# The first block of a recommendation tower looks up its tables in fp32 as they came in, and the low parts are made later, in place

## The chip, the cores and the metric

One core of a Trainium2 chip runs the whole program. The metric is the device time of one launch in microseconds. TensorE multiplies, VectorE and ScalarE work on SBUF and PSUM, GpSimd issues the gathers, and the sync engine's queue (SP) issues all other DMAs.

## The reference

For 2048 samples, 26 embedding rows of 128 numbers are read (one per table), all their dot products with each other and with the sample's dense row are formed, and the result goes through three layers:

```python
e = stack([tbl_f[ids[:, f]] for f in range(26)], axis=1)      # (2048, 26, 128)
sd = einsum('bfd,bd->bf', e, dense)
ss = einsum('bfd,bgd->bfg', e, e); pairs = ss[:, iu, ju]      # i < j
h = concatenate([dense, sd, pairs, dense], axis=1)            # 128 + 351 + 128
h = maximum(h @ W_top1 + b_top1, 0)                           # 512
h = maximum(h @ W_top2 + b_top2, 0)                           # 256
y = h @ W_top3
```

Everything is float32. Ten of the tables have 1000 rows; the kernel pads them to 1024.

## The kernel before, in words

**Tiling.** The samples are cut into 16 tiles of 128, and two tiles make a block, so there are 8 blocks (s = 0 to 7). Sixteen of the 26 tables are gathered row by row by GpSimd (`rows`), 16 gathers for each tile, and turned by TensorE in four groups of four (`turn`). The ten small tables are *looked up* on TensorE instead, two at a time: pair q (0 to 4) holds tables 2q and 2q+1. For a pair, VectorE compares the ids of 256 samples for two tables, which lie in `idb`, with the row numbers in `row_of`, in 8 chunks of 128 table rows (`compare_ids`, line 591), and so makes `onehot`. TensorE multiplies the table's chunks with it into the PSUM bank `lk`, and ScalarE copies `lk` to `eT` (`looked_out`, line 491).

**High and low parts.** A lookup in fp32r uses a table split in two: ScalarE writes the rounded high part twice, once into PSUM (`hi_for_low`, line 482, in the banks `gm` or `mx`) and once into `table_hi` (line 483); VectorE subtracts the PSUM copy from the raw table and gets `table_lo` (line 576). Each chunk then takes two matmuls of 128x128 by 128x256, lines 354 and 356. The raw tables pass through three slots of the tile `weights`, so table 3 can only be loaded once table 0 has been split, and so on; the weights of the layers come into the same slots last.

**A block.** TensorE's order in the loop body is: pair 0, transposes of the previous tile's features (`turn_feats`, line 413), pairs 1 to 3 each with a `turn` behind it, the last pair (`last_pair`), the fourth turn, layer 1 of the previous tile (lines 421, 426), the dot products of the first tile (`gram`, line 403: 128 small matmuls of 27 by 27), two turns, layer 2 of the previous tile (line 436), a turn, `turn_feats` of the first tile, a turn, its layer 1, the second gram, its layer 2. The loop is a hardware loop of 8 passes over one piece of code, with branches for what differs. VectorE and ScalarE run unrolled code in an order written by hand. `features` on VectorE (lines 596 to 613) takes the gram out of PSUM and packs its triangle.

**Differences between blocks.** In block 0, tables 8 and 9 are gathered by GpSimd (`extra`) and turned by TensorE (line 363), not looked up. In blocks 1, 3, 5 and 7 table 9 is gathered, in 2, 4 and 6 it is looked up; table 8 is looked up in all of these. A matmul in fp32, as in the grams and the layers, is two records in the profile where a matmul in fp32r is one, and a transpose is one.

Of the kernel before, what the change touches and what calls it, by code (L numbers as in the profile page):

```python
# [44 lines left out]
def dlrm_tower_kernel(nc, dense_columns, ids, id_columns, tables, W_top1, b_top1, W_top2, b_top2, W_top3, y):  # L45
    fp32 = mybir.dt.float32
# [5 lines left out]
    P = 128  # L52
# [18 lines left out]
    NM = len(LOOKED)  # L71


    NM0 = 8
    PAIRS, PAIRS0 = NM // 2, NM0 // 2
    RAW = 3
# [3 lines left out]
    RAW_AT = (0, 1, 2, 0, 1, 2, 0, 1, 2, 0)  # L80

    LOW_AT = (0, 1, 0, 1, 0, 1, 0, 1, 1, 1)
    RAW_COUNT = [RAW_AT[:j + 1].count(RAW_AT[j]) for j in range(NM)]
    order = slot_order(F)
    assert PAIRS == 5 and PAIRS0 == 4 and ITEMS == 27
# [15 lines left out]
    pair_order = [(0, q) for q in range(PAIRS0)] + [(s, q) for s in range(1, S) for q in MADE]  # L101
# [14 lines left out]
    with ctx:  # L116
# [15 lines left out]
        table_hi = sb("table_hi", [P, NM, VC, D], fp32r)  # L132
        table_lo = sb("table_lo", [P, NM, VC, D], fp32r)
# [8 lines left out]
        weights = sb("weights", [P, RAW * VC * D])  # L142
# [5 lines left out]
        lk = [pb(f"lk{j}", [P, 2, BS]) for j in range(2)]  # L148
# [5 lines left out]
        hi_for_low = [gm[:, :, :].rearrange("p i f -> p (i f)"), mx_banks[:, :, :, :].rearrange("p j m b -> p (j m b)")]  # L154
# [5 lines left out]
        raw_in = [sem(f"raw_in{j}") for j in range(RAW)]  # L160
# [32 lines left out]

        W2 = 2 * VC * D
        assert (ZC + 1) * N1 <= W2 and M1 * N2 <= VC * D
        w1 = weights[0:ZK, 0:ZC * N1].rearrange("p (k n) -> p k n", k=ZC)
        w1s = weights[:, ZC * N1:(ZC + 1) * N1]
        w2 = weights[:, W2:W2 + M1 * N2].rearrange("p (k n) -> p k n", k=M1)
# [3 lines left out]
        extra = [gram_i[:, 0:T * D // SLOT, :].rearrange("p g f -> p (g f)").rearrange("p (i d) -> p i d", i=T), last_rows]  # L202

        def raw_table(j):

            at = VC * D * RAW_AT[j]
            return weights[:, at:at + VC * D]

        def raw_slot_free(eng, j):

            eng.wait_ge(hi_ok, j + 1)
            eng.wait_ge(lo_ok, j + 1)
# [4 lines left out]
        def _(sp):  # L217
            ids_t = ids.rearrange("(p n) f -> p n f", n=N)
            raw_t = [tables[f].rearrange("(p c) d -> p (c d)", c=VC) for f in LOOKED]

            def load_ids(s, q):
                n = pair_at[s, q]
                if n >= 2:

                    before, r = pair_order[n - 2]
                    sp.wait_ge(onehot_ok[r % HOT], VC * made_with(before, r))
# [16 lines left out]
            load_ids(0, 0)  # L243
# [3 lines left out]
            load_ids(0, 1)  # L247
            load_table(2)
            load_dense(0)
            load_dense(1)  # L250
            sp.dma_start(w1d, W_top1[D + Z:D + Z + D, :]).then_inc(w1d_in, 16)
            with nc.allow_non_contiguous_dma(reason="a few hundred words, once"):
# [3 lines left out]
            for j in range(RAW, NM):  # L256
                load_table(j)
                if j == 3:
                    load_ids(0, 2)
                if j == 5:  # L260
                    load_ids(0, 3)
                if j == 8:
                    load_ids(1, 2)

            raw_slot_free(sp, 7)
            sp.dma_start(w1s, W_top1[0:D, :]).then_inc(w1s_in, 16)
            load_ids(1, 0)
            raw_slot_free(sp, 8)
            sp.dma_start(w2, W_top2.rearrange("(k p) n -> p k n", p=P)).then_inc(w2_in, 16)
            raw_slot_free(sp, 9)  # L270
            sp.dma_start(w1, W_top1[D:D + Z, :].rearrange("(k p) n -> p k n", p=ZK)).then_inc(w1_in, 16)
            load_ids(1, 1)
# [428 lines left out]
```

## Time and profile before

| | |
|---|---|
| median of 3 runs | 362.91 us (362.66 to 363.54) |
| the profiled execution's own time | 362.42 us |
| its span | 360.1 us |
| mean granted TensorE clock | 0.976 of full |
| TensorE busy | 325.6 us (90%) |
| VectorE, ScalarE, GpSimd busy | 262.1, 112.9, 254.4 us |

Between the span and the device time lie 2.3 us. Blocks end with layer 2 of their second tile: block 0 at 65.94 us, block 1 at 106.49 us, block 2 at 148.05 us. TensorE is busy all the time from about 50 us on; before that it has gaps.

### The profile page before, as it was taken

Reading aid. Unit: us, or ns where it says so; the run is one execution under the profiler, and the core shown is the slowest. Engines: PE = TensorE matmul, PEld = TensorE weight load, DVE = VectorE, ACT = ScalarE, POOL = GpSimd, SP = SyncE. Lnnn points to the kernel's source line nnn. Section 1 sums busy time; section 2 is a strip of 40 time slices with the busy share of each in tenths; the row PEclk is TensorE's granted clock in tenths of the full one; section 3 lists DMA queues with packets and bytes.
Section 4 is the critical chain, followed back from the end, with each engine's and each line's share of the span. In section 5 each row is a group of like instructions: output and inputs, shape, how many; then the busy total and the mean of one; then the engine's idle time right before and its main releaser. Section 6 shows DMA issues by size and latency. Waiting matters only on the chain.

```text
span 360.1 us, 14167 instructions
## 1 busy us (share of the span) xinstructions
PE 325.6 (90%) x6236; PEld 308.5 (86%) x6236; DVE 262.1 (73%) x500; ACT 112.9 (31%) x221; POOL 254.4 (71%) x275
## 2 busy tenths in 40 slices
PE   0467777999999999999999999999999999999996
PEld 0467767999889989999889989899889998899885
DVE  2999869599757958499767968399766977492221
ACT  2666712123312224123312224033312223023231
POOL 5777777777777777777777777777777777777400
PEclk9996959999999999999999999999999999999999
DMA  7975853334332441333332441334331433322100
GB/s 207 295 248 202 250 147 86 90 80 114 84 94 56 107 117 54 92 80 110 89 91 56 110 117 51 92 83 107 90 89 51 117 91 79 88 53 56 44 0 3
DMA packets 20381, 36.63 MB, mean 102 GB/s; under 512 B 6253, under 2 KB 9197, under 8 KB 20364
## 3 DMA queue, kind: packets, MB, share of 16 engines
q0 software_dynamic: 8576, 17.58, 19.1%
q1 hardware_dynamic: 11788, 18.85, 18.0%
q8 instruction: 7, 0.11, 0.1%
q14 instruction: 10, 0.08, 0.1%
HBM read 36.40 MB, written 0.01 MB: 101 GB/s over the span
## 4 chain that ended last, share of the span: by engine, by line
PE 82%; DVE 9%; ACT 3%; issue 3%; DMA 2%; SPq 0%; DVEq 0%
PE lk L354 17%; PE lk L356 17%; PE gm L403 15%; PE mx L426 13%; PE mx L436 8%; PE tp L391 7%; DVE onehot L591 6%; PE mx L421 4%; DVE table_lo L576 2%; ACT eT L502 2%; DMA idb<-in_id_columns_dram 1%; DMA weights<-in_tbl_dram 1%; PE mx L413 1%; ACT featsT L509 1%; DVE gram_i L596 0%
## 5 line engine op out<-in xcount | busy, mean ns | idle before, releaser
L329 POOL DMA_INDIRECT rows<-in_tbl_dram,ids_sb x256 | 242.3, 946 | 79.5 <-issue 77.1
L591 DVE TENSOR_SCALAR onehot<-idb,row_of 128x513 fp32r<-128x513 int32 x312 | 206.0, 741 | 24.5 <-PE lk L356 18.2
L354 PE MATMUL lk<-onehot,table_hi 128*128 128x256 f32 x592 | 149.7, 292 | 19.4 <-DVE table_lo L576 19.4
L356 PE MATMUL lk<-onehot,table_lo 128*128 128x256 f32 x592 | 145.5, 285 | 0.0
L354 PEld LDWEIGHTS lk<-onehot,table_hi 128*128 128x128 f32 x592 | 114.8, 194 | 20.2 <-issue 20.0
L356 PEld LDWEIGHTS lk<-onehot,table_lo 128*128 128x128 f32 x592 | 114.6, 194 | 0.2
L491 ACT ACTIVATE eT<-lk 128x512 f32<-128x512 f32 x40 | 26.7, 669 | 141.1 <-PE lk L356 135.6
L403 PE MATMUL gm<-eT 128*27 128x27 f32 x4096 | 54.1, 195 | 11.3 <-issue 4.5
L403 PEld LDWEIGHTS gm<-eT 128*27 128x27 f32 x4096 | 44.9, 105 | 20.8 <-issue 17.5
L596 DVE STREAM_TRANSPOSE gram_i<-gm 128x864 f32<-128x864 f32 x16 | 17.3, 1083 | 59.9 <-PE gm L403 59.9
L426 PE MATMUL mx<-featsT,weights 117*128 117x128 f32 x384 | 54.4, 278 | 1.0 <-ACT featsT L509 0.2
L502 ACT ACTIVATE eT<-tp 128x512 f32<-128x512 f32 x64 | 39.1, 625 | 44.4 <-PE tp L391 36.9
L426 PEld LDWEIGHTS mx<-featsT,weights 117*128 117x128 f32 x384 | 48.3, 192 | 2.5 <-ACT featsT L509 2.5
L391 PE MATMUL tp<-ident,rows 128*128 128x128 f32 x256 | 39.0, 283 | 0.0
L391 PEld LDWEIGHTS tp<-ident,rows 128*128 128x128 f32 x256 | 30.7, 145 | 1.3 <-ACT eT L502 0.3
L515 ACT ACTIVATE h1T<-mx,b 128x128 f32<-128x128 f32 x64 | 20.0, 364 | 37.1 <-PE mx L426 37.1
L436 PE MATMUL mx<-weights,h1T 128*128 128x256 f32 x128 | 31.2, 386 | 0.0
L436 PEld LDWEIGHTS mx<-weights,h1T 128*128 128x128 f32 x128 | 23.0, 190 | 3.0 <-ACT h1T L515 0.3
L421 PE MATMUL mx<-dT,weights 128*128 128x128 f32 x128 | 25.1, 277 | 0.0
L421 PEld LDWEIGHTS mx<-dT,weights 128*128 128x128 f32 x128 | 19.6, 193 | 0.0
L621 DVE TENSOR_TENSOR h<-mx,b 128x256 f32<-128x256 f32 x16 | 6.7, 420 | 9.1 <-PE mx L436 9.0
L308 POOL DMA_INDIRECT last_rows<-in_tbl_dram,ids_sb x10 | 9.5, 947 | 3.0 <-issue 3.0
(33 smaller groups left out, 102.8 us busy)
## 6 DMA issues: line engine op xcount, KB each, us to landing
idb<-in_id_columns_dram SPq DMA_DIRECT2D x39, 258.0 KB
weights<-in_tbl_dram SPq DMA_DIRECT2D x10, 512.0 KB, 5.7
rows<-in_tbl_dram,ids_sb POOLq DMA_INDIRECT x256, 2.5
dT<-in_r_dense_features_dram SPq DMA_DIRECT2D x16, 64.0 KB
weights<-in_W_top_dram SPq DMA_DIRECT2D x1, 702.0 KB
weights<-in_W_top_dram SPq DMA_DIRECT2D x1, 512.0 KB
h1T<-in_W_top_dram SPq DMA_DIRECT2D x1, 256.0 KB, 8.7
weights<-in_W_top_dram SPq DMA_DIRECT2D x1, 256.0 KB, 3.6
```

Of the source, the lines that this page charges most:

```text
L329: pool.indirect_dma_start(rows[t % T][:, x - NM, :], None, tables[f], bass.IndirectOffsetOnAxis(ids_sb[:, t, f:f + 1], 0)).then_inc(rows_i ...
L354: pe.matmul(lk[q % 2][:, h, :], table_hi[:, j, c, :], onehot[q % HOT][:, c, BS * h:BS * h + BS], start=(c == 0), stop=False)
L356: last_mm = pe.matmul(lk[q % 2][:, h, :], table_lo[:, j, c, :], onehot[q % HOT][:, c, BS * h:BS * h + BS], start=False, stop=(c == VC - 1))
L391: last_mm = pe.transpose(tp[(FILLS * i + k) % 2][:, j, :], rows[i][:, x - NM, :], ident[:, :])
L403: last_mm = pe.matmul(gm[SLOT * c:SLOT * c + ITEMS, at, 0:ITEMS], items, items, start=True, stop=True)
L421: pe.matmul(out[:, m % 2, :], w1s[:, P * m:P * m + P], dT[:, i, :], start=True, stop=False)
L426: last_mm = pe.matmul(out[:, m % 2, :], w1[:, k, P * m:P * m + P], featsT[:, k, :], start=False, stop=(k == ZC - 1))
L436: last_mm = pe.matmul(mx[1][:, 0:M2, :].rearrange("p m b -> p (m b)"), h1T[:, k, :], w2[:, k, :], start=(k == 0), stop=(k == M1 - 1))
L491: act.activation(eT[:, :, 2 * q:2 * q + 2], lk[q % 2][:, :, :].rearrange("p f n -> p n f"), ACT.Copy).then_inc(looked_copied, 1)
L502: act.activation(eT[:, P * (t % T):P * (t % T) + P, quad[0]:quad[0] + len(quad)], tp[n % 2][:, 0:len(quad), :].rearrange("p f n -> p n f") ...
L515: last_op = act.activation(h1T[:, m, :], mx[i % 2][:, j, :], ACT.Relu, bias=b1[:, m:m + 1])
L591: dve.tensor_scalar(onehot[q % HOT][:, c, 0:IDP * IDW], idb[n % 2][:, :, 0:IDW], row_of[:, c:c + 1], None, ALU.is_equal).then_inc(onehot_o ...
```

## The change

All ten raw tables get a place of their own, `table_raw`, at the same address as `table_lo`, and are loaded at the start without waits. Block 0's four pairs are looked up ahead of the loop from `table_raw` in fp32 (`look_up_raw_pair`), one matmul for each chunk instead of two, but a matmul in fp32; `onehot` is read with its type changed. For the first table of a pair each chunk waits for its own comparison only. The low parts are written over the raw tables after the raw lookups: four of them between the other work of block 0, the other six once all five pairs of block 0 have been copied out, since `lk` is now one of the three PSUM places for the high copies. The ids of block 0's pairs have four places of their own. The comparison for pair 2 of block 1 moves from ahead of `features(0)` to behind `last_layer(0)`. TensorE starts with 32 transposes of the identity. In the loop's first pass pairs 0 to 3 are branched over. Tables gathered in blocks: 8 and 9 in block 0 as before, 9 now in 2, 4 and 6 in place of 1, 3, 5 and 7. The weights w1, w1s and w1d are loaded early.

```diff
-    RAW_AT = (0, 1, 2, 0, 1, 2, 0, 1, 2, 0)
-    LOW_AT = (0, 1, 0, 1, 0, 1, 0, 1, 1, 1)
+    LOW_AT = (0, 1, 0, 1, 2, 1, 2, 1, 2, 1)
...
+        with nc.sbuf_tensor("table_raw", [P, NM, VC, D], fp32) as table_raw:
+            pass
         table_lo = sb("table_lo", [P, NM, VC, D], fp32r)
...
-                if j >= RAW:
-                    raw_slot_free(sp, max(r for r in range(j) if RAW_AT[r] == RAW_AT[j]))
-                sp.dma_start(raw_table(j), raw_t[j]).then_inc(raw_in[RAW_AT[j]], 16)
+                sp.dma_start(raw_table(j), raw_t[j]).then_inc(raw_in[j], 16)
...
-                    if t % T == 0 and k == FILLS - 1 and (t == 0 or t // T % 2 == 1):
+                    if t // T % 2 == 0 and t % T == 0 and k == FILLS - 1:
...
+            def look_up_raw_pair(q):
+                if q != 1:
+                    pe.wait_ge(looked_copied, max(q - 1, 0) + 1)
+                for h in range(2):
+                    j = 2 * q + h
+                    pe.wait_ge(raw_in[j], 16)
+                    for c in range(VC):
+                        if h == 0:
+                            pe.wait_ge(onehot_ok[q % HOT], VC * (q // HOT) + c + 1)
+                        last_mm = pe.matmul(lk[q % 2][:, h, :], table_raw[:, j, c, :],
+                                            onehot[q % HOT][:, c, BS * h:BS * h + BS].bitcast(fp32),
+                                            start=(c == 0), stop=(c == VC - 1))
+                last_mm.then_inc(looked_up, 1)
...
             def any_block(s):
-                for q in range(PAIRS0):
-                    look_up_pair(s, q)
-                    if q == 0:
-                        with pe.If(s > 0):
+                with pe.If(s > 0):
+                    for q in range(RAW_PAIRS):
+                        look_up_pair(s, q)
+                        if q == 0:
                             turn_feats(T * s - 1, 1)
...
                 turn(s, 1, 2)
+                pe.wait_ge(lo_ok, NM)
                 turn_feats(T * s, 0)
...
             pe.wait_ge(ident_ok, 1)
+            with pe.Fori(0, 8):
+                for j in range(QUAD):
+                    pe.transpose(tp[1][:, j, :], ident[:, :], ident[:, :])
+            for q in range(RAW_PAIRS):
+                look_up_raw_pair(q)
+                if q > 0:
+                    turn(0, 0, q - 1)
             with pe.Fori(0, S) as s:
                 any_block(s)
...
+            act.wait_ge(looked_copied, PAIRS + 1)
+            for n in range(4, NM):
+                high_for_low(n)
             items_out(1, 0)
...
-            table_low(9)
-            compare_ids(1, 2)
+            for n in range(4, NM):
+                table_low(n)
             features(0)
             compare_ids(1, 0)
             compare_ids(1, 1)
...
                 last_layer(a - T)
+                if s == 1:
+                    compare_ids(1, 2)
                 compare_ids(s, 3)
```

ScalarE, from block 0's pair 3 on. Before, the high parts of tables 8 and 9 stand ahead of the last four copies to `eT`:

```order
L482 ACTIVATE mx<-weights 128x1024 [waits lo_ok,raw_in2]
L483 ACTIVATE table_hi<-weights 128x1024
L482 ACTIVATE mx<-weights 128x1024 [waits lo_ok,raw_in0]
L483 ACTIVATE table_hi<-weights 128x1024
L491 ACTIVATE eT<-lk 128x256x2 [waits looked_up]
L502 ACTIVATE eT<-tp 128x128x4 [waits turned]
L491 ACTIVATE eT<-lk 128x256x2 [waits looked_up]
L502 ACTIVATE eT<-tp 128x128x4 [waits turned] x3
L509 ACTIVATE featsT<-mx 117x384 [waits mx_filled]
```

Now, the same four copies and what follows them:

```order
L516 ACTIVATE eT<-lk 128x256x2 [waits looked_up]
L527 ACTIVATE eT<-tp 128x128x4 [waits turned]
L516 ACTIVATE eT<-lk 128x256x2 [waits looked_up]
L527 ACTIVATE eT<-tp 128x128x4 [waits turned]
L509 ACTIVATE lk<-table_raw 128x1024 [waits looked_copied]
L509 ACTIVATE mx<-table_raw 128x1024 [waits lo_ok]
L509 ACTIVATE lk<-table_raw 128x1024 [waits lo_ok]
L509 ACTIVATE mx<-table_raw 128x1024 [waits lo_ok]
L509 ACTIVATE lk<-table_raw 128x1024 [waits lo_ok]
L509 ACTIVATE mx<-table_raw 128x1024 [waits lo_ok]
L527 ACTIVATE eT<-tp 128x128x4 [waits turned] x2
L534 ACTIVATE featsT<-mx 117x384 [waits mx_filled]
```

Six high copies now stand between the last copy of the first tile and the turned items of the second.

VectorE, around `features(0)` of block 0. Before:

```order
L636 MEMSET gm 128x1024 [waits lo_ok]
L576 TENSOR_TENSOR table_lo<-weights,mx 128x1024 [waits hi_for_low_ok]
L640 TENSOR_TENSOR weights<-weights,h1T 128x512 [waits w1d_in,w1s_in]
L576 TENSOR_TENSOR table_lo<-weights,mx 128x1024 [waits hi_for_low_ok]
L591 TENSOR_SCALAR onehot<-idb,row_of 128x513 [waits looked_up,idb_in0]
L591 TENSOR_SCALAR onehot<-idb,row_of 128x513 x7
L596 STREAM_TRANSPOSE gram_i<-gm 128x864 [waits gram_done]
```

Now:

```order
L683 TENSOR_TENSOR weights<-weights,h1T 128x512 [waits w1d_in,w1s_in]
L615 TENSOR_TENSOR table_lo<-table_raw,lk 128x1024 [waits looked_up,hi_for_low_ok]
L615 TENSOR_TENSOR table_lo<-table_raw,mx 128x1024 [waits looked_up,hi_for_low_ok]
L615 TENSOR_TENSOR table_lo<-table_raw,lk 128x1024 [waits looked_up,hi_for_low_ok]
L615 TENSOR_TENSOR table_lo<-table_raw,mx 128x1024 [waits looked_up,hi_for_low_ok]
L615 TENSOR_TENSOR table_lo<-table_raw,lk 128x1024 [waits hi_for_low_ok]
L615 TENSOR_TENSOR table_lo<-table_raw,mx 128x1024 [waits hi_for_low_ok]
L639 STREAM_TRANSPOSE gram_i<-gm 128x864 [waits gram_done]
```

Six subtractions, each waiting for one of ScalarE's copies, took the place of the comparison ahead of the transpose that begins `features(0)`.

## Rows read from the trace of the kernel before

**Rows 1.** Two lines of the page: TensorE's busy time; TensorE's instruction queue.

```profile
PE 325.6 (90%) x6236; PEld 308.5 (86%) x6236; DVE 262.1 (73%) x500; ACT 112.9 (31%) x221; POOL 254.4 (71%) x275
...
q8 instruction: 7, 0.11, 0.1%
```

**Rows 2.** The chain that ended last: start us, duration us, what.

```profile
35.41 3.91 DMA weights<-in_tbl_dram
...
41.35 0.54 ACT eT L491
...
43.64 1.18 PE gm L403 x71
...
47.34 2.54 issue
...
50.27 2.88 PE tp L391 x12
53.15 0.64 PE mx L413 x3
53.79 0.85 PE tp L391 x4
...
57.96 0.67 PE mx L426 x6
...
60.99 1.92 issue
...
64.02 1.92 PE mx L436 x8
...
66.89 0.12 PE lk L354
```

**Rows 3.** Timeline, all engines, first 18 us: start, duration, engine, line, operation.

```profile
1.29 0.29 POOL L297 TENSOR_SCALAR_AFFINE_SELECT ident<-ident 128x128 f32<-128x128 f32 x1 [0.17 <-POOL ident L295]
...
6.38 5.33 DVE L591 TENSOR_SCALAR onehot<-idb,row_of 128x513 fp32r<-128x513 int32 x8 [6.38 <-DMA idb<-in_id_columns_dram]
...
7.59 1.03 ACT L482 ACTIVATE gm<-weights 128x1024 fp32r<-128x1024 f32 x1 [5.37 <-DMA weights<-in_tbl_dram]
...
11.63 1.21 DVE L576 TENSOR_TENSOR table_lo<-weights,gm 128x1024 fp32r<-128x1024 f32 x1
...
12.94 1.03 ACT L482 ACTIVATE gm<-weights 128x1024 fp32r<-128x1024 f32 x1 [1.45 <-DVE table_lo L576]
...
14.12 0.55 PE L354 MATMUL lk<-onehot,table_hi 128*128 128x256 f32 x1 [14.12 <-DVE table_lo L576]
...
17.87 0.28 PE L356 MATMUL lk<-onehot,table_lo 128*128 128x256 f32 x1
```

**Rows 4.** Timeline of VectorE, 37 to 91 us.

```profile
37.84 1.22 DVE L576 TENSOR_TENSOR table_lo<-weights,mx 128x1024 fp32r<-128x1024 f32 x1 [0.24 <-ACT mx L482]
...
50.32 1.08 DVE L596 STREAM_TRANSPOSE gram_i<-gm 128x864 f32<-128x864 f32 x1 [3.11 <-PE gm L403]
...
52.13 10.56 DVE L591 TENSOR_SCALAR onehot<-idb,row_of 128x513 fp32r<-128x513 int32 x16
...
69.85 21.05 DVE L591 TENSOR_SCALAR onehot<-idb,row_of 128x513 fp32r<-128x513 int32 x32 [2.71 <-PE lk L356]
```

**Rows 5.** Timeline of ScalarE: the high copy behind which 37.84 waits.

```profile
36.77 1.03 ACT L482 ACTIVATE mx<-weights 128x1024 fp32r<-128x1024 f32 x1
```

**Rows 6.** Stretches: length, busy time of each engine, granted clock, DMA share, GB/s.

```profile
5.00:10.00 5.00, 0.00 (x0) 0.00 (x0) 3.62 (x6) 2.40 (x3) 3.78 (x5) 1.00 0.92 350
...
29.00:34.50 5.50, 5.38 (x25) 5.41 (x26) 5.50 (x9) 4.60 (x7) 4.24 (x5) 0.50 0.81 292
34.80:36.00 1.20, 1.20 (x11) 1.12 (x10) 1.20 (x2) 0.24 (x1) 0.91 (x1) 0.96 0.24 67
50.30:55.10 4.80, 4.80 (x23) 4.54 (x24) 4.74 (x13) 2.53 (x5) 3.58 (x5) 0.50 0.19 54
55.30:58.00 2.70, 2.70 (x25) 2.70 (x25) 2.70 (x5) 0.70 (x3) 2.09 (x3) 0.98 0.19 52
```

More of the change, by code:

```diff
@@ L71, in dlrm_tower_kernel @@
     NM = len(LOOKED)
-    NM0 = 8
-    PAIRS, PAIRS0 = NM // 2, NM0 // 2
-    RAW = 3
+    PAIRS = NM // 2
+    RAW_PAIRS = 4
     HOT = 3
-    RAW_AT = (0, 1, 2, 0, 1, 2, 0, 1, 2, 0)
-    LOW_AT = (0, 1, 0, 1, 0, 1, 0, 1, 1, 1)
-    RAW_COUNT = [RAW_AT[:j + 1].count(RAW_AT[j]) for j in range(NM)]
+    LOW_ORDER = tuple(range(NM))
+    LOW_AT = (0, 1, 0, 1, 2, 1, 2, 1, 2, 1)
     order = slot_order(F)
-    assert PAIRS == 5 and PAIRS0 == 4 and ITEMS == 27
+    assert PAIRS == 5 and ITEMS == 27
     Z = F * (F + 1) // 2
@@ L100, in dlrm_tower_kernel @@
     MADE = (2, 0, 1, 3, 4)
-    pair_order = [(0, q) for q in range(PAIRS0)] + [(s, q) for s in range(1, S) for q in MADE]
+    pair_order = [(1, q) for q in range(PAIRS)] + [(s, q) for s in range(2, S) for q in MADE]
     pair_at = {what: i for i, what in enumerate(pair_order)}
@@ L146, in dlrm_tower_kernel @@
         ident = sb("ident", [P, P])
-        lk = [pb(f"lk{j}", [P, 2, BS]) for j in range(2)]
+        lk_banks = pb("lk", [P, 2, 2, BS])
+        lk = [lk_banks[:, j, :, :] for j in range(2)]
         tp = [pb(f"tp{j}", [P, QUAD, P]) for j in range(2)]
@@ L159, in dlrm_tower_kernel @@
         dense_in = [sem(f"dense_in{j}") for j in range(T)]
-        raw_in = [sem(f"raw_in{j}") for j in range(RAW)]
+        first_idb_in = [sem(f"first_idb_in{q}") for q in range(RAW_PAIRS)]
+        raw_in = [sem(f"raw_in{j}") for j in range(NM)]
         w1s_in = sem("w1s_in")
@@ L477, in table_high, with high_for_low @@
             def table_high(j):
-                act.wait_ge(raw_in[RAW_AT[j]], 16 * RAW_COUNT[j])
-                if j >= 2:
-                    act.wait_ge(lo_ok, j - 1 if j < NM0 else j)
-                act.activation(hi_for_low[LOW_AT[j]].bitcast(fp32r), raw_table(j), ACT.Copy).then_inc(hi_for_low_ok, 1)
+                act.wait_ge(raw_in[j], 16)
                 act.activation(table_hi[:, j, :, :].rearrange("p c d -> p (c d)"), raw_table(j),
                                ACT.Copy).then_inc(hi_ok, 1)
+            def high_for_low(n):
+                j, place = LOW_ORDER[n], LOW_AT[n]
+                last = max((m for m in range(n) if LOW_AT[m] == place), default=None)
+                if last is not None:
+                    act.wait_ge(lo_ok, last + 1)
+                act.activation(hi_for_low[place].bitcast(fp32r), raw_table(j), ACT.Copy).then_inc(hi_for_low_ok, 1)
             def looked_out(s, q):
@@ L521, in _ @@
             act.sem_inc(mx_copied, OUT + 1)
-            table_high(0)
-            table_high(1)
-            table_high(2)
-            for q in range(PAIRS0):
-                for j in (2 * q + 3, 2 * q + 4):
-                    if j < NM0:
-                        table_high(j)
-                if q == 2:
-                    dense_out(0)
-                    dense_out(1)
-                if q == 3:
-                    table_high(8)
-                    table_high(9)
-                looked_out(0, q)
-                if q > 0:
-                    items_out(0, q - 1)
-            looked_out(0, PAIRS0)
-            items_out(0, FILLS - 1)
+            for j in range(4):
+                table_high(j)
+            looked_out(0, 0)
+            table_high(4)
+            table_high(5)
+            looked_out(0, 1)
+            items_out(0, 0)
+            table_high(6)
+            table_high(7)
+            high_for_low(0)
+            high_for_low(1)
+            looked_out(0, 2)
+            items_out(0, 1)
+            high_for_low(2)
+            table_high(8)
+            table_high(9)
+            high_for_low(3)
+            dense_out(0)
+            dense_out(1)
+            looked_out(0, 3)
+            items_out(0, 2)
+            looked_out(0, 4)
+            items_out(0, 3)
+            act.wait_ge(looked_copied, PAIRS + 1)
+            for n in range(4, NM):
+                high_for_low(n)
             items_out(1, 0)
@@ L629, in _ @@
             dve.wait_ge(row_of_ok, 1)
[L630 removed]
+            for q in range(RAW_PAIRS):
                 compare_ids(0, q)
[L632 to L635 removed]
+            for n in range(3):
+                table_low(n)
+            dve.wait_ge(lo_ok, 3)
             dve.memset(gm[:, :, :].rearrange("p i f -> p (i f)"), 0.0).then_inc(gram_turned, 1)
[L637 removed]
+            table_low(3)
             dve.wait_ge(w1s_in, 16)
```

110 lines of the change are left out of this document (53 added, 57 removed).

## The prediction

> **What bounds the kernel now.** I read the page first. TensorE is busy for 90% of the span [rows 1], and the chain that ended last runs through it from 43.64 us to the end, so a microsecond taken from TensorE's work after that point is a microsecond of the result, and nothing on another engine counts unless TensorE waits for it. Before that point the chain is made of comparisons and low parts on VectorE, then the load of table 9 (3.91 us from 35.41) and the split of that table on ScalarE, then the copies from 41.35 us on [rows 2]. Block 0 is therefore bound by preparing tables, and the change attacks just that. From 43.64 to the end of block 0 at 65.94 the chain has two pieces called issue, 2.54 and 1.92 us, inside the two grams [rows 2]. They occur in the first pass of the loop only, and TensorE's instruction queue moved seven pieces in the whole run [rows 1]: I read them as code that is loaded for the first time. In the same stretch TensorE's clock is at its lower level of 1.2 GHz until about 55.2 us [rows 6].
>
> **Start to the end of pair 3.** VectorE's first comparisons run from 6.38 us, and table 0 is there at 7.59 [rows 3]. Four pairs of comparisons cost 21.05 / 4 = 5.26 us each [rows 4], and now follow each other with no low parts between them: 11.6, 16.9, 22.1 and 27.4 us. TensorE no longer waits until 14.12 for the first split [rows 3]: it follows the first table's chunks and ends table 0 at 12.2. No row shows a lookup in fp32. The nearest is layer 2, also a 128x128 by 128x256 matmul in fp32: 8 records in 1.92 us, 0.24 each, so 0.48 a matmul [rows 2]. Lower bounds are layer 1, with half the columns, 0.67 / 6 = 0.11 a record, 0.22 for two, and further off the fp32r lookup, 0.12 for all its columns [rows 2]. I take 0.24, as shape and type are the same. Then table 1 ends at 12.2 + 8 x 0.48 = 16.0; three pairs of 16 x 0.48 = 7.68 and two turns of 0.48 (12 transposes took 2.88 at the half clock [rows 2]) bring pair 3's end to 40.0. VectorE, done at 27.4, is hidden behind it, and so is ScalarE, which has ten high parts, four PSUM copies and a few more operations of about 1.03 us for these 40 us [rows 5]. The doubled matmul price thus eats nearly all that the missing waits give: the copies of pair 3, at 41.35 before [rows 2], start 1.35 us earlier. Loads are no bound: all ids and tables are some 6.2 MB, at 350 GB/s [rows 6] 18 us, and pair 1's need, 1.8 MB, lands near 10 us.
>
> **The new chain behind pair 3.** Four copies lead to the gram, 43.64 - 41.35 = 2.3 us as before, so it starts at 42.3. Its code is loaded for the first time, and I keep a wait as before; it ends by 48.5. What is late next is not the gram. Six high copies into PSUM and six subtractions begin only when `lk` is copied out, at about 42.2, and `features(0)` stands behind them on VectorE, as do the turned items of the second tile on ScalarE. One PSUM place goes round in 1.21 + 0.10 + 1.03 + 0.04 = 2.38 us (the subtraction at 11.63, the gap to the copy at 12.94, the copy at 36.77, the gap to 37.84) [rows 3 to 5], and two places alternate. The first subtraction starts at 43.25, the third at 45.65, the fifth at 48.0, the sixth 1.15 later, and it ends at 50.35. `features(0)` takes 52.13 - 50.32 = 1.8 us [rows 4] and 0.1 for the signal: 52.25. `turn_feats`, at 53.15 in the chain before [rows 2], starts at 52.5: 0.65 earlier. Of the 1.35 us little is left, since the low parts now stand in series with the first tile's features.
>
> **The clock.** With its queue empty between 49 and 52 us TensorE will be at 1.2 GHz when it starts again. Before, it came back to dense work at 50.27 and was at 2.4 GHz from 55.2 on, 4.9 us later, from 29.1 it took until about 34.7, 5.6 us, and at the start from 14.12 to 17.7, where records fall to 0.28 us, 3.6 us [rows 2, 3, 6]. At 52.5 + 4.9 = 57.4 instead of 55.2, the stretch behind `turn_feats` has 4.9 us at the half clock where it had 2.05; half of the difference is lost, 1.4 us (0.8 to 1.8 for a return after 3.6 to 5.6 us). So block 0 ends at 65.94 - 0.65 + 1.4 = 66.7, the wait of 1.92 in the second gram kept.
>
> **Block 1.** The comparison for pair 2 was done before; now three comparisons in a row, 15.8 us, follow `last_layer(0)`, which ends about 1.0 us (an estimate from the two VectorE operations it has) behind layer 2: they end at 66.7 + 1.0 + 15.8 = 83.5. TensorE asks for the last of them after four pairs of 32 x 0.117 = 3.75 us, three turns and a `turn_feats`: 66.7 + 15.0 + 1.4 + 0.4 = 83.5. A tie: I take 0.2 us of waiting, with 0 and 2 as ends, the upper if the ids for it land late, as they are asked for only when pair 2's comparison is done. `load_dense(2)` waits in the SP queue behind that same load, and ScalarE's copies behind `dense_out`; pair 1's copy then comes at about 76, and pair 3 needs it at 79, so this costs nothing. GpSimd's queue issues two gathers less.
>
> **The last table.** Seven blocks used to hold four gathered tables 9 (1, 3, 5, 7) and three looked up; now three (2, 4, 6) and four. One lookup more is 16 x 0.12 = 1.9 us, less two transposes at 0.12: +1.65 us, in full, as TensorE is the bound there [rows 1, 2].
>
> **The sum.** +0.8 (block 0), +0.2 (comparisons), +1.65 (one lookup): +2.65 us on the profiled execution's 362.42, 365.1 us. The median of the runs lies 0.5 above that execution; I leave 365.1 as the forecast and count the 0.5 in the range.
>
> **Rivals.** *The first lookups are cheaper than layer 2.* If a raw lookup's record costs less than 0.24, all four pairs end earlier, by 112 x the difference. At 0.223 that is 1.9 us: 363.2. It decides the sign at about 0.20: at 0.12 the comparisons would bind, pair 3 would end near 32, and the result would be about 357. For it speaks only that the moving operand is the same tile as in the fp32r lookups; against it, the equal shape and type of layer 2. Chance 0.15, mostly near 360.
>
> *The clock does not fall, or the code is there in time.* Then block 0's tail loses neither the 1.4 nor the 1.0 it lost before (365.1 - 2.4 = 362.7), or not the 1.92 (363.2). Against it: a gap of three microseconds before `turn_feats`. Chance 0.15.
>
> *The transposes of the identity do not raise the clock.* From 50.3 to 55.1 TensorE ran mostly transposes (19 of 23 records; the rest is layer 1) at the half clock, and from 55.3 on it was at the full one [rows 2, 6]: transposes count, and I let the warm-up do its work. The Trainium skill, "TensorE: Matmul & The Clock Gate", Part 4, says that in transpose mode the full clock does not engage; by that rule, the trace would not have risen there. If they do not count, pair 0 runs at 1.2 GHz for 3.6 to 5.6 us, partly in the shadow of the comparisons: +0.9 to +1.9, 366.5. Chance 0.1.
>
> *The loop's code no longer stays loaded.* The four raw pairs put 64 matmuls in fp32, 256 instructions with their weight loads, ahead of the loop. Before, the code waits of 2.54 + 1.92 us are paid once [rows 2]. If each pass paid them, 7 x 4.46 = 31 us: 396. The seven pieces of 16 KB (0.11 MB [rows 1]) came once for eight passes, so the loop stayed where it was, and it hardly grows. The Trainium skill, "Runtime: NRT & Kernel Launch", "Instruction fetch mechanics", holds that a branch to code outside a window of two pages costs a fetch; the trace's single load of the loop speaks against so small a window. Chance 0.04; in another 0.04 the comparisons of block 1 cost their 2 us.
>
> **How the numbers follow.** The forecast has 0.52: 363.4 to 366.9. The range of 8 in 10 reaches down into the two faster-going cases and up over the warm-up case: 361.0 to 368.0. A measurement of this kernel tells 0.3%, 1.1 us, from no change, that is 361.8 to 364.0. Faster: most of the first rival and a little of the second, 0.17. Same: the rest of the second and the forecast's lower edge, 0.23. Slower: 0.60.
>
> **What would show each step.** TensorE's first raw lookup at 7.6 us and its records at 0.24; pair 3's copy at 40; six alternating copies and subtractions from 42.2 to 50.4, with `features(0)` behind them; a half clock until about 57; layer 2 of block 0 ending at 66.7; comparisons back to back in block 1 with at most a short wait of TensorE; odd blocks 1.65 us longer and even ones shorter by as much. Records under 0.2, a full clock behind 52 us, or code waits in later blocks would make it wrong.

## The result and the profile after

The changed kernel takes **360.3 us** (median of 5 runs, 359.73 to 361.17) against 362.91 for the kernel before in the same sitting (median of 5, 362.66 to 364.14): a ratio of 0.9923, with an interval of 0.9899 to 0.9946. It is faster by 0.8%. Forecast were 365.1 and a range from 361.0 up, so the forecast missed in sign and the time lies below the range.

The profiled execution took 359.73 us with a span of 358.16; before they were 362.42 and 360.15. Of the 2.7 us, 2.0 lie in the span and 0.7 outside it (1.6 us outside instead of 2.3).

The same two lines of the page as in [rows 1], of the kernel after:

```profile
PE 340.6 (95%) x6282; PEld 319.3 (89%) x6282; DVE 262.3 (73%) x500; ACT 112.9 (32%) x221; POOL 252.6 (71%) x273
...
q8 instruction: 8, 0.13, 0.1%
```

TensorE works 15 us more and the kernel is still shorter: the work has moved into the start, where TensorE stood idle. One piece of code more is loaded than before.

The chain that ended last, kernel after, to the end of block 0, as in [rows 2] (start us, duration us, what; L345 is the raw lookup, L412 the gram, L400 the turns, L422 `turn_feats`, L445 layer 2):

```profile
1.71 6.15 PE tp L484 x32
7.86 14.46 PE lk L345 x64
...
22.76 6.91 PE lk L345 x32
...
30.11 6.92 PE lk L345 x32
37.05 0.65 ACT eT L516
...
43.44 2.19 issue
...
46.23 2.87 PE tp L400 x12
49.10 0.22 issue
49.32 0.98 PE mx L422 x3
...
57.23 1.80 issue
...
79.41 0.39 PE lk L364
```

No load and no low part is left ahead of 37 us. A raw lookup's record takes 6.91 / 32 = 0.216 us. Pair 3's copy starts at 37.05, where it was 41.35 [rows 2] and was forecast at 40.0. The two code waits are there, 2.19 and 1.80 us for 2.54 and 1.92 [rows 2]. `turn_feats` starts at 49.32, forecast at 52.5.

VectorE's timeline, kernel after, as in [rows 4]:

```profile
40.16 1.22 DVE L615 TENSOR_TENSOR table_lo<-table_raw,lk 128x1024 fp32r<-128x1024 f32 x1 [3.72 <-issue]
...
45.93 1.22 DVE L615 TENSOR_TENSOR table_lo<-table_raw,mx 128x1024 fp32r<-128x1024 f32 x1
47.06 1.08 DVE L639 STREAM_TRANSPOSE gram_i<-gm 128x864 f32<-128x864 f32 x1
...
49.00 10.55 DVE L634 TENSOR_SCALAR onehot<-idb,row_of 128x513 fp32r<-128x513 int32 x16
```

The new series is as expected, only earlier: from the first high copy, which ScalarE starts at 39.05, to the end of the last subtraction at 47.15 it takes 8.1 us (forecast 50.35 - 42.2 = 8.15), then `features(0)` 1.9.

Stretches of the kernel after; columns as in [rows 6]:

```profile
4.00:6.40 2.40, 2.40 (x13) 2.40 (x12) 0.52 (x1) 0.00 (x0) 1.79 (x3) 1.00 0.93 332
6.60:7.80 1.20, 1.20 (x12) 1.20 (x11) 1.20 (x3) 0.66 (x1) 0.89 (x2) 1.00 1.00 390
...
46.20:49.10 2.90, 2.90 (x16) 2.24 (x12) 2.87 (x10) 1.25 (x2) 2.19 (x3) 0.50 0.20 54
49.20:50.80 1.60, 1.48 (x6) 1.37 (x7) 1.60 (x3) 0.46 (x2) 1.29 (x2) 0.50 0.27 74
51.00:54.00 3.00, 3.00 (x29) 3.00 (x28) 3.00 (x6) 1.58 (x4) 2.08 (x4) 0.97 0.17 44
```

In the first two stretches TensorE runs the transposes of the identity. Up to 6.6 us the trace has their records 0.21 us apart, from 6.8 on 0.11. Transposes later in the same trace stand 0.21 us apart where the granted clock is 0.50 (46.2 to 49.1) and 0.11 where it is full, so the start is read as 1.2 GHz up to 6.6 us and 2.4 GHz behind it, although the clock column says 1.00 for both. In the twelve turns TensorE is at 1.2 GHz, and it is back at 2.4 GHz from about 50.9 us, not 57.4.

The last work of a pass of the loop is layer 2 of the block's first tile (that of the second tile follows in the next pass), and the ends of the blocks, here and in the rows before, are read there. Block 0 ends at 62.0 us; before it ended at 65.9, and 66.7 was forecast. The seven later blocks take 40.5, 41.6, 40.0, 41.6, 40.7, 41.5 and 38.8 us before, 284.7 in all, and 42.5, 40.0, 41.7, 40.5, 41.7, 39.9 and 40.2 after, 286.5. What follows block 7 takes 9.5 and 9.7. So the span's -2.0 is -4.0 in block 0 and +2.0 behind it.

### The profile page after: what moved, and what is told of

It is laid out like the page before. It is cut to its first block, busy times and chain, and to the rows that moved or that the text cites. A ratio compares the mean times of both kernels' runs of the same rounds, so it can differ in the third digit from the quotient of the medians.

```text
span 358.2 us, 14280 instructions
## 1 busy us (share of the span) xinstructions
PE 340.6 (95%) x6282; PEld 319.3 (89%) x6282; DVE 262.3 (73%) x500; ACT 112.9 (32%) x221; POOL 252.6 (71%) x273
## 4 chain that ended last, share of the span: by engine, by line
PE 87%; DVE 5%; issue 4%; ACT 3%; POOL 0%; POOLq 0%; DVEq 0%
PE lk L364 16%; PE lk L366 16%; PE gm L412 15%; PE mx L435 13%; PE lk L345 8%; PE tp L400 7%; PE mx L445 7%; DVE onehot L634 4%; PE mx L430 3%; PE tp L484 2%; ACT eT L527 2%; PE mx L422 1%; ACT featsT L534 1%; DVE gram_i L639 1%; ACT eT L516 0%
## 5 line engine op out<-in xcount | busy, mean ns | idle before, releaser
L634 DVE TENSOR_SCALAR onehot<-idb,row_of 128x513 fp32r<-128x513 int32 x296 | 195.1, 740 | 21.2 <-PE lk L366 15.3
L364 PE MATMUL lk<-onehot,table_hi 128*128 128x256 f32 x536 | 132.0, 288 | 0.7 <-DVE onehot L634 0.7
L366 PE MATMUL lk<-onehot,table_lo 128*128 128x256 f32 x536 | 128.3, 281 | 0.0
L364 PEld LDWEIGHTS lk<-onehot,table_hi 128*128 128x128 f32 x536 | 101.2, 189 | 1.1 <-DVE onehot L634 0.9
L366 PEld LDWEIGHTS lk<-onehot,table_lo 128*128 128x128 f32 x536 | 101.0, 189 | 0.2
L412 PE MATMUL gm<-eT 128*27 128x27 f32 x4096 | 53.0, 194 | 10.8 <-issue 4.6
L412 PEld LDWEIGHTS gm<-eT 128*27 128x27 f32 x4096 | 44.0, 104 | 20.1 <-issue 17.1
L639 DVE STREAM_TRANSPOSE gram_i<-gm 128x864 f32<-128x864 f32 x16 | 17.3, 1083 | 55.3 <-PE gm L412 55.3
L400 PE MATMUL tp<-ident,rows 128*128 128x128 f32 x256 | 39.0, 283 | 0.1
L400 PEld LDWEIGHTS tp<-ident,rows 128*128 128x128 f32 x256 | 30.7, 145 | 1.7 <-ACT eT L527 0.3
L445 PE MATMUL mx<-weights,h1T 128*128 128x256 f32 x128 | 31.2, 387 | 0.0
L345 PE MATMUL lk<-onehot,table_raw 128*128 128x256 f32 x128 | 28.8, 382 | 0.0
L345 PEld LDWEIGHTS lk<-onehot,table_raw 128*128 128x128 f32 x128 | 23.8, 190 | 4.1 <-DVE onehot L634 1.1
L445 PEld LDWEIGHTS mx<-weights,h1T 128*128 128x128 f32 x128 | 23.0, 190 | 3.0 <-ACT h1T L540 0.3
```

The lines of the kernel that those rows point to most:

```text
L345: last_mm = pe.matmul(lk[q % 2][:, h, :], table_raw[:, j, c, :], onehot[q % HOT][:, c, BS * h:BS * h + BS].bitcast(fp32), start=(c == 0), ...
L364: pe.matmul(lk[q % 2][:, h, :], table_hi[:, j, c, :], onehot[q % HOT][:, c, BS * h:BS * h + BS], start=(c == 0), stop=False)
L366: last_mm = pe.matmul(lk[q % 2][:, h, :], table_lo[:, j, c, :], onehot[q % HOT][:, c, BS * h:BS * h + BS], start=False, stop=(c == VC - 1))
L400: last_mm = pe.transpose(tp[(FILLS * i + k) % 2][:, j, :], rows[i][:, x - NM, :], ident[:, :])
L412: last_mm = pe.matmul(gm[SLOT * c:SLOT * c + ITEMS, at, 0:ITEMS], items, items, start=True, stop=True)
L445: last_mm = pe.matmul(mx[1][:, 0:M2, :].rearrange("p m b -> p (m b)"), h1T[:, k, :], w2[:, k, :], start=(k == 0), stop=(k == M1 - 1))
```

## The experiments

Kernels that ran together are compared with the same runs of the kernel before (medians 362.92, 362.75 and 362.86 in three sittings); each ratio is to it. Every edit is made to the changed kernel where nothing else is said. One profile was kept of each kernel, and where TensorE's clock falls or stays up in block 0 alone makes about 1 us between two traces.

**The price of a fp32 record.** Layer 2 issues its matmuls twice.

```diff
-                for k in range(M1):
+                for k in list(range(M1)) + list(range(M1)):
```

> The changed kernel with layer 2's four matmuls issued twice in a row for each tile, 8 more records of 128x128 by 128x256 in fp32 for 16 tiles. If a record costs 0.216 us and the 1.92 us behind a gram holds a cost of 0.19 for the entry, the second eight cost 1.73 us each time: 16 x 1.73 = 27.7, 388.0 us, and a group behind a gram shows 3.65. If the record costs 0.24 as I took it: 16 x 1.92 = 30.7, 391.0, and a group shows 3.84.

Measured: 389.36 us, ratio 1.0763 (1.0715 to 1.0810). Its chain, first layer 2 of block 0's first tile, which stands behind a gram, then that of its second tile, which stands behind turns:

```profile
59.71 3.65 PE mx L445 x16
...
93.19 3.46 PE mx L445 x16
```

Sixteen records cost 3.46 us behind a turn, 0.216 each, and 3.65 behind a gram. Eight cost 1.92 behind a gram ([rows 2]) and 1.73 behind turns, as the chain of the kernel before also shows, in block 1:

```profile
93.66 1.73 PE mx L436 x8
```

The difference of 0.19 us does not double, so it is paid once at the entry behind the gram's small matmuls, and a record of this shape costs 0.216 wherever it stands, the same as the raw lookup. The 1.92 us from which 0.24 was taken contained the entry. By the medians the 29.1 us more lie between the two sums; the profiled executions differ by 27.7, which is 16 x 1.73.

**Pair 3 as late as it was forecast.** The edit puts 24 transposes ahead of pair 3, first written out, then in a small loop that adds nine instructions of code.

```diff
+                if q == 3:
+                    for _ in range(24):
+                        pe.transpose(lk[q % 2][:, 0, 0:P], ident[:, :], ident[:, :])
```

> The changed kernel with 24 more transposes of the identity ahead of pair 3's raw lookup, 24 x 0.11 = 2.65 us, about the 2.95 by which my forecast had pair 3's copy too late. Theory: everything behind hangs on that copy, so +2.65, 362.95 us, and the rest of my error is the clock's. Rival: there is slack behind pair 3 (code loading, subtractions), and less than 1.3 us arrives. Second question: the waits called issue in block 0's grams lie at 96 and 224 of the 256 records of the first and at 156 of the second; if they are places in the code, 256 instructions apart, the 48 instructions added ahead bring them to 72 and 200, and to 132; if they are a matter of time or of DMA traffic they stay where they are or vanish.

Measured: 393.22 (profiled), 361.2, 381.99 and 383.81 us in four executions of the same kernel. Its instruction queue, and what TensorE waited for in the whole run (us in total, times, longest):

```profile
q8 instruction: 35, 0.57, 0.7%
```

```profile
PE lk L367 <- issue: 11.7, 3, 4.3
PE gm L415 <- issue: 7.0, 6, 2.1
```

This run answers another question than it was made for. With 48 instructions more, three of four executions are long, and the profiled one loads 35 pieces of code instead of 8, with waits for code in later blocks too (the blocks take up to 50.5 us). The fourth, of the same code, took 361.2 us; what decides between the two isn't shown. The second question has its answer as well. In the changed kernel the waits in block 0's grams stand behind records 96 and 224 of the first and 156 of the second. Here those of the first gram stand behind 72 and 200, as forecast for places in the code, and at 132 in the second there is only a gap of 0.2 us. With nine instructions more (next run) they stand behind 92 and 220, and with 112 fewer (below) behind 152 in the first gram and 212 in the second. The waits are thus tied to places in the code, 256 instructions apart. The delay had to be made with hardly any code:

```diff
+                if q == 3:
+                    with pe.Fori(0, 12):
+                        for _ in range(2):
+                            pe.transpose(lk[q % 2][:, 0, 0:P], ident[:, :], ident[:, :])
```

> The changed kernel with 24 transposes of the identity ahead of pair 3's raw lookup, as before, but in a small loop, so that only 9 instructions are added and the block loop stays in seven pieces of code. Theory: pair 3's copy and everything behind it shift by 24 x 0.11 = 2.65 us or a little more; block 0 ends near 64.6 us (61.9 in the changed kernel), less what comes back in the last block where GpSimd is done earlier (1.2 us): 361.8 to 363 us. Rival: slack behind pair 3, less than 1 us arrives at the end of block 0.

Measured: 362.46 us, ratio 0.9989 (0.9966 to 1.0011). Its chain:

```profile
33.04 6.92 PE lk L349 x32
39.99 0.66 ACT eT L520
...
50.08 1.00 DVE gram_i L643
...
52.27 0.99 PE mx L426 x3
...
60.74 1.48 issue
...
63.78 2.82 PE mx L449 x8
66.59 0.12 PE lk L368
```

With pair 3's copy at 39.99, `turn_feats` starts at 52.27 (forecast 52.5) and block 0 ends at 66.6 (forecast 66.7). The series behind the copy was therefore sound. That the end fits as well is in part luck, because two misses cancel. The clock was forecast to come back 4.9 us behind `turn_feats`, at 57.4, and came back at about 55.3; from `turn_feats` to the second gram it took 6.0 us, where the changed kernel took 5.5 and the forecast had 6.9. Then the clock fell a second time, in the second gram's code wait, which was not forecast:

```profile
62.20:63.80 1.60, 1.58 (x104) 1.52 (x104) 0.15 (x1) 0.00 (x0) 1.18 (x2) 0.50 0.38 104
```

The rest of that gram and layer 2 (2.82 us for 1.92) run at the half clock, and this gram with its layer 2 takes 8.3 us for 7.2 in the changed kernel. So the block's end is 4.6 us later: 2.95 from the copy, 0.5 from the later return of the clock and 1.1 from its second fall. The expectation of 64.6 missed the last two. At the end of the run 2.2 us are left by the medians. 1.2 us are given back in the last block, 38.9 us for 40.2, since its first gram takes 2.3 us there instead of 3.6.

**What a rest ahead of the turns costs.** The second tile's last three turns wait until `features(0)` is done.

```diff
+                pe.wait_ge(feats_ok, 1)
```

> The changed kernel with TensorE waiting for block 0's first features ahead of its three turns rather than behind them, which makes the empty stretch that my forecast had assumed ahead of turn_feats (46.2 to 49.0 us); in later blocks the wait is met already. Theory: the three turns, 1.3 us at the full clock or 2.9 at the half, come on the path, and the clock returns 3.6 to 5.6 us after 49.0 rather than at 50.9: +2.9 + 0.9 to 1.9, 363.9 to 365.1 us. Rival: the time of the return does not depend on what TensorE does in that stretch (50.9 again); +2.9 or less, 363.2.

Measured: 361.58 us, ratio 0.9974 (0.9949 to 0.9999). Its chain and its stretches:

```profile
49.69 2.92 PE tp L400 x12
52.61 0.64 PE mx L422 x3
53.25 0.85 PE tp L400 x4
```

```profile
52.00:54.00 2.00, 2.00 (x11) 2.00 (x10) 2.00 (x4) 1.01 (x3) 1.45 (x2) 0.50 0.22 49
54.00:56.00 2.00, 2.00 (x13) 2.00 (x13) 2.00 (x4) 0.83 (x2) 1.39 (x3) 0.60 0.31 92
56.00:60.00 4.00, 3.89 (x150) 3.57 (x152) 3.77 (x6) 1.25 (x4) 3.09 (x4) 1.00 0.38 99
```

TensorE comes back from its rest at 49.7 and is at 2.4 GHz from about 55.5; in the changed kernel it began the turns at 46.2 and was there at 50.9. In these two runs the clock returns 5.8 and 4.7 us behind the beginning of the *turns*. Block 0 ends 3.3 us later, but the time was forecast at 363.9 or more: 1.3 us come back in the last block, whose first gram is again the short one. In the changed kernel the turns fill the time in which the low parts are made, and the clock is nearly back when `turn_feats` starts. That was the forecast's second slip. No fixed delay comes out of these runs: in the run with the delay the clock was back 3.0 us after the rest ended at 52.27, and in the kernel before with only the gathers moved (below) 2.6 us after the turns began at 50.29, where the kernel before itself took 4.9.

**The series of six low parts.** All six through one PSUM place instead of two in turn.

```diff
-    LOW_AT = (0, 1, 0, 1, 2, 1, 2, 1, 2, 1)
+    LOW_AT = (0, 1, 0, 1, 2, 2, 2, 2, 2, 2)
```

> The changed kernel with the six late high copies all in one PSUM place, so that copy and subtraction no longer alternate between two: 6 x 2.38 = 14.3 us in place of 8.1. Theory: this series stands on the path to features(0) of block 0, which would start near 53.2 instead of 47.1; TensorE is empty from about 49.1 on, its clock, back at 50.9 in the changed kernel, falls again or stays low and returns 3.6 to 5.6 us after turn_feats. Result +6.2 and 0 to 2 for the clock: 366.5 to 368.5. Rival: the late low parts are hidden behind gram and turns; +3 or less.

Measured: 366.19 us, ratio 1.0114 (1.0079 to 1.0150). Its chain:

```profile
40.51 1.23 DVE table_lo L615
...
52.09 1.22 DVE table_lo L615
53.31 1.00 DVE gram_i L639
```

One place goes round in (52.09 - 40.51) / 5 = 2.32 us (2.38 from the rows before), `features(0)` comes 6.2 us later, and block 0 ends at 70.3, 8.3 later; the other 2.1 us are TensorE at the half clock, in layer 1 and again in the second gram and layer 2 (2.92 us for 1.92). The time is just below the forecast's 366.5, as the last block gives back 1.3. The series is on the path, at the price that the prediction gave it.

**The transposes of the identity.** Without them, and written out instead of looped.

```diff
-            with pe.Fori(0, 8):
-                for j in range(QUAD):
-                    pe.transpose(tp[1][:, j, :], ident[:, :], ident[:, :])
```

> The changed kernel without the 32 transposes of the identity at the start. Theory: they bring TensorE's clock up at 6.5 us, before the first lookup; without them pair 0 runs at 1.2 GHz for 3.6 to 5.6 us, partly in the comparisons' shadow, and pair 3's copy comes 0.9 to 1.9 us later: 361.2 to 362.2. Rival (transposes do nothing for the clock, or pair 0 hides it all): 360.3.

Measured: 360.94 us, ratio 0.9970 (0.9944 to 0.9997); block 0 ends 0.9 us later. Pairs 0 and 1 take longer in its chain, where the changed kernel has `7.86 14.46` for the same 64 records:

```profile
7.66 15.52 PE lk L345 x64
```

Without them pair 0's records stand 0.43 us apart until 10.7 us and 0.22 behind it. So the transposes raise the clock and are worth 0.9 us in the trace of block 0; by the medians 0.6, less than the 0.9 to 1.9 expected, and the intervals overlap, so they don't separate it from nothing.

```diff
-            with pe.Fori(0, 8):
+            for _ in range(8):
```

> The changed kernel with its 32 transposes at the start written out one after the other, where a loop of 8 passes held 4: the same work at the same time, but 51 instructions more of TensorE's code ahead of the block loop. Code theory: pieces of 256 instructions are loaded, eight are held, the block loop of the changed kernel lies in seven, and 51 more push its end into an eighth, so that pieces are loaded in every pass: the instruction queue shows some 35 pieces or more (8 in the changed kernel), waits called issue at the loop's start and in later blocks, 380 us or more in most executions. Rival (the 382.9 us of the delayed kernel came from its 24 extra transposes and the clock): 360.3, 8 pieces.

Measured: 361.46 (profiled, 8 pieces of code), 361.02, 374.77 and 370.01 us. The same work in 51 instructions more of code: two executions near the changed kernel, two some 10 and 14 us above it. The profiled one is short and contradicts the theory's 35 pieces and 380 us; its waits for code have moved to other places, as in the run with the written-out delay. The two long ones have no trace, so that they reload code is a guess.

**Table 9 in odd blocks again.** The changed kernel with the gathers where they were before, and the kernel before with them in even blocks.

```diff
-                    if t // T % 2 == 0 and t % T == 0 and k == FILLS - 1:
+                    if t % T == 0 and k == FILLS - 1 and (t == 0 or t // T % 2 == 1):
```

> The changed kernel with the gathers of table 9 back in blocks 1, 3, 5 and 7. My theory: TensorE is the bound there, one lookup less is 16 x 0.117 - 2 x 0.11 = 1.65 us less in full, so 360.3 - 1.65 = 358.65 us. Rival: block 1 is bound by VectorE's comparisons in the changed kernel, so a gather there buys nothing, the other blocks are a trade of equals, and the time stays at 360.3 (within 0.3).

Measured: 359.92 us, ratio 0.9930 (0.9905 to 0.9955). What TensorE waited for behind 60 us, and the end of its chain:

```profile
PE tp L401 <- DMA rows<-in_tbl_dram,ids_sb: 1.1, 2, 0.6
```

```profile
337.65 2.61 DMA rows<-in_tbl_dram,ids_sb
...
340.40 0.63 PE tp L401 x4
```

One lookup less for TensorE, 1.65 us, and nothing comes of it: 0.4 by the medians, and the blocks behind block 0 take 286.6 us together for 286.5. The chain up to 340 us now runs through GpSimd. Its last gather starts at 337.65, as it did before (337.44), though block 0 ended 3.8 us earlier: with two gathers more GpSimd is the bound, and the waits for rows cost 1.1 us. In the changed kernel its last gather starts at 335.1 and no row is waited for behind 60 us.

> The kernel before with only the gathers of table 9 moved to blocks 2, 4 and 6. My theory: one lookup more, 362.9 + 1.65 = 364.55 us. Rival (this move is a source of the gain measured): 362.9 or less.

Measured: 363.74 us, ratio 1.0020 (1.0001 to 1.0038), span 361.7 for 360.1. In the kernel before, the same move costs 0.8 us by the medians, half of the 1.65 forecast. The spans differ by 1.6, but that this fits is luck: 1.1 of it lie in block 0, which does the same work in both kernels, and where layer 2 took 3.31 us for 1.92, at the half clock. Behind block 0 the move costs 0.5 us. Three blocks are about 1.5 us longer and three as much shorter, and in the last one the lookup more is nearly paid by a first gram of 2.3 us for 3.8, since GpSimd is done earlier. The move alone is thus no gain.

**How much more the start could give.** The second raw lookup of each pair reads 16 columns instead of 256 in seven of its eight chunks, so most of that lookup is left out; the number of instructions stays.

```diff
+                        width = 16 if h == 1 and c < VC - 1 else BS
```

> The changed kernel where seven of the eight matmuls of each pair's second raw lookup take 16 columns in place of 256 and do not count (most of four lookups is left out in block 0); the number of instructions stays as it is, unlike in the kernel with one chunk. TensorE loses some 28 x 0.4 = 11 us of raw lookups. Theory: the price of fp32 holds block 0; then VectorE's comparisons (done at 26.8) and ScalarE's queue bind: pair 3's copy at 29 to 31 in place of 37.05, block 0 ends 5 to 8 us earlier, and near 355 us after part of it is given back to GpSimd, whose last gathers end at 336 and more whatever TensorE does (a wait for rows appears in the last blocks): 356 to 359. Rival: pair 3's copy near 37 anyway.

Measured: 362.07 us, ratio 0.9989 (0.9963 to 1.0015). Its waits of TensorE in the whole run, and its chain:

```profile
PE tp L401 <- DMA rows<-in_tbl_dram,ids_sb: 6.2, 3, 3.3
PE gm L413 <- issue: 5.7, 4, 1.7
```

```profile
47.53 2.50 DMA rows<-in_tbl_dram,ids_sb
50.16 1.09 PE tp L401 x4
```

Cheaper lookups bring nothing; 356 to 359 us were expected. GpSimd's gathers, one each 1.25 us, put the rows for the second tile's last turn in place at about 50.1 us, and the changed kernel's TensorE starts that turn at 50.14, just behind them. As long as the gathers stand as they do, the start has no more to give. Block 0 even ends 2.75 us later than in the changed kernel, though the turn starts at the same time: TensorE has rested, is back at 2.4 GHz only at 53.9, and the clock falls again in the second gram (layer 2 takes 3.32 us). The rival that saw 357 us for cheap lookups overlooked this bound.

The same idea with one chunk only instead of eight takes 112 instructions out of the code ahead of the loop:

```diff
+                    chunks = range(VC) if h == 0 else (VC - 1,)
```

> The changed kernel where the raw lookup of the second table of each pair multiplies one chunk instead of eight (so seven eighths of four lookups are left out of block 0): TensorE's raw lookups lose 28 x 0.432 = 12.1 us. Theory: the price of fp32 is what holds block 0 now; without it VectorE's comparisons (done at 26.8) and then ScalarE's high parts and the zeroing of the gram's bank bind, pair 3's copy starts near 29 and the result falls by 4 to 7 us, 353 to 356. Rival: something else ends near 37 anyway (table loads, gathers, code), and it falls by less than 2.

Measured: 447.08 us, ratio 1.2363 (1.2299 to 1.2428). Its instruction queue and its largest waits:

```profile
q8 instruction: 70, 1.15, 1.2%
```

```profile
PE lk L365 <- issue: 44.5, 7, 7.1
PE gm L413 <- issue: 24.4, 16, 2.2
```

*Less* code ahead of the loop, and every pass loads code again (7 waits for seven later passes, 16 for sixteen grams). So it is not the length of the program that counts. That it is where the loop lies against the borders of the 16 KB pieces fits the moved waits, but is inferred.

**What GpSimd's gathers cost TensorE.** Rows are gathered for the first two tiles only.

```diff
-                    for x in QUADS[k]:
+                    for x in QUADS[k] if t < T else []:
```

> The changed kernel where GpSimd gathers the sixteen large tables for the first two tiles only (the rows of the other fourteen are left out and the first ones are used again). Theory: a gram takes 3.5 to 3.8 us while GpSimd's gathers run and 2.3 us when they are over, as in the last block; without them all grams from tile 2 on take 2.3 us, 13 or 14 x 1.2 to 1.5 = 16 to 20 us less: 341 to 344 us. Rival: the last gram is short because VectorE makes no comparisons then; the grams stay at 3.5 us and the time at 360.

Measured: 342.29 us, ratio 0.9455 (0.9425 to 0.9485); TensorE does all of its work. A gram in its chain:

```profile
86.55 2.27 PE gm L412 x147
```

In the changed kernel the same gram stands in six parts with short gaps and takes 91.21 - 87.46 = 3.75 us, and only the last one, with GpSimd done since 336, is like this:

```profile
344.29 2.30 PE gm L412 x147
```

The thirteen grams between block 0 and the last one take 1.2 to 1.8 us more each in the changed kernel, 17.9 us in all; the run is 18 us shorter. VectorE still makes all its comparisons here, so the rival is out. Whether it is GpSimd's issuing or the rows' DMA traffic that slows the grams, this run can't tell. This is also why a late block 0 is partly given back: in the runs with the looped delay, the early wait and the one PSUM place, block 7's first gram comes behind GpSimd's last gather and takes 2.3 us instead of 3.6.

## Why the prediction was wrong, point by point

**Start to the end of pair 3: the step that failed.** A unit price was read from a row that holds an entry cost. "8 records in 1.92 us, 0.24 each" should have been 1.73 / 8 = 0.216, which the trace of before also shows wherever layer 2 stands behind turns. 112 x 0.024 is 2.7 us, and table 0 was done some 0.3 earlier than forecast, as the first comparison began 0.5 earlier than before; measured, 2.95 in all. The first rival priced just this (363.2 at 0.223) at a chance of 0.15. It asked for a record near 0.20 to turn the sign, but by the prediction's own sum 365.1 - 112 x 0.024 = 362.4 is no longer above the kernel before. It also took the lateness as worth only its own length. The run with the delay shows it worth 4.6 us at the end of block 0 in its trace, since it moves the clock too. That run's profiled execution took 363.44 us, not 365.1, with block 0 as forecast: 0.7 us of the rest lie outside the span and 0.8 behind block 0.

**The new chain behind pair 3: right.** Series 8.1 us (8.15), `features(0)` 1.9 (1.9), `turn_feats` 0.3 behind it.

**The clock: the second slip.** A rest ahead of `turn_feats` was supposed and the return counted from there. The gram ended at 46.2, the turns filled the time to 49.1, and the half clock lasted 1.6 us behind the start of `turn_feats`, not 4.9. From there to the second gram it took 5.5 us where 6.9 were forecast. With 3.2 for the earlier `turn_feats` and 0.1 from the code wait this is the 4.7 by which block 0 ended early. In the run with the delay the rest did come, so the supposed rest follows from the first slip; but its 4.9 us to the return did not come true there either (3.0), nor did the prediction see that the clock may fall again in the second gram. Both code waits came as forecast; the second rival (the clock does not fall) did not come true.

**Block 1: right.** TensorE waited 0.7 us for the last comparison; 0.2 were forecast, between 0 and 2.

**The last table: the term was right, what it says of the change was not.** The blocks behind block 0 take 1.8 us more, 1.85 forecast, and 1.4 of it lie in block 7, where a lookup came in place of a gathered table. But it was counted as pure loss. Undone, it brings nothing, because GpSimd, which the prediction named only as "two gathers less", is the next bound; and in the kernel before it costs 0.5 behind block 0, because the last block's gram gets shorter.

**Outside the span** 1.6 us instead of 2.3: not foreseen. All versions of the changed kernel have 1.5 to 1.7, both with the old start 2.1 to 2.3. No run tells why; it stays open, and it is a quarter of the gain.

**The transposes raise the clock: right.** Their records go from 0.21 us apart to 0.11 while nothing else runs on TensorE. The Trainium skill, "TensorE: Matmul & The Clock Gate", Part 4, says that the full clock does not engage in transpose mode. For these transposes the measurement says otherwise.

**The loop's code: it stayed loaded, but the reason was not sound.** The changed kernel has 8 pieces. But "it hardly grows" was no safe reason: 48 instructions more (in three of four executions) or 112 less ahead of the loop bring 22 to 87 us; the rival had 31.

The sum in the trace: -4.0 (block 0) + 2.0 (behind it) - 0.7 (outside) = -2.7; the prediction had +0.8, +1.85 and 0.

## What to carry to other kernels

Read a unit price from a row in the middle of like work and compare it with a second place where the same group stands; the remainder is an entry cost, and multiplied by a hundred records it decides a sign. Before pricing a saving or a loss on the busiest engine, find the time of the engine that comes next (here GpSimd, whose last gather starts near 335 us in the changed kernel and near 337.5 with two gathers more, whether block 0 ends at 62 or at 70 us). Before taking an agreement as proof, compare the parts too: in one run here a fitting total was made of misses that cancel, in another of a difference that came from elsewhere. Where an edit shifts the code of a hardware loop, look at the instruction queue's pieces in several executions, even if the edit stands far ahead of the loop.

## What the runs showed of the hardware

- A group of matmuls in fp32 behind small fp32 matmuls pays 0.19 us once (3.65 against 3.46 us, 1.92 against 1.73).
- A gram of 256 records takes 2.27 to 2.30 us with GpSimd still and 3.5 to 4.1 while it gathers. What they share isn't shown.
- In block 0, after a rest or a code wait, TensorE was back at 2.4 GHz 2.6 to 5.8 us after it had work again. The second gram's code wait in block 0 (1.3 to 2.9 us) left the clock up in some traces (those of the kernel before and the changed kernel) and brought it down in others (layer 2 in 2.8 to 3.3 us for 1.9). What decides isn't shown.
- TensorE's code comes in pieces of 16 KB. The waits for it stand 256 instructions apart and move with the code. With 7 or 8 pieces in the whole run the loop of eight passes never loads again; with 35 or 70 it does, in profiled executions of 393 and 444 us. The Trainium skill, "Runtime: NRT & Kernel Launch", "Instruction fetch mechanics", gives TensorE 128 KiB, which is eight pieces. The 7 and 8 pieces that stayed loaded agree with that. The same section of the Trainium skill says that a branch outside a window of two pages costs a fetch. The trace does not bear this out, since each pass jumps back over more than two pieces without a wait. That a loop touching eight pieces is one too many is an inference from the counts; the borders were not moved one by one, and the same code ran in 361.2 and in 393 us.
